# Rounding the output weights on ScalarE and taking the maximum ahead of the inversion in an attention stage

**Profile.** The page is one execution under the profiler, slowest core; times in us unless marked ns, Lnnn a source line. Parts: engine busy times, 40 slices in busy tenths (PEclk is TensorE's granted clock), DMA queues, the critical chain, the costliest instruction groups (busy, mean ns, idle before and its releaser), DMA issues. The chain is left out here.

```text
span 1174.2 us, 21658 instructions
## 1 busy us (share of the span) xinstructions
PE 1060.0 (90%) x7513; PEld 886.8 (76%) x7513; DVE 692.5 (59%) x1397; ACT 524.9 (45%) x1481; POOL 559.6 (48%) x774
## 2 busy tenths in 40 slices
PE   5998999999766999999999999996837999999995
PEld 5987778888555888888888888876726888888883
DVE  4686768663367688888888888855681222222221
ACT  4312221120166777777777777722332333333331
POOL 5442164354467666666666666620042444544442
PEclk9999999999979999999999999998958999999998
DMA  7843363527676947474757653059894788898885
GB/s 235 276 144 112 123 182 92 156 89 155 172 176 142 201 110 180 118 189 128 186 137 163 154 135 109 37 211 363 366 262 124 165 196 179 182 194 185 187 185 92
DMA packets 92286, 199.28 MB, mean 170 GB/s; under 512 B 8672, under 2 KB 50656, under 8 KB 90464
## 3 DMA queue, kind: packets, MB, share of 16 engines
q1 hardware_dynamic: 77888, 146.10, 44.1%
q0 software_dynamic: 13536, 49.29, 19.7%
q10 hardware_dynamic: 768, 2.62, 0.9%
HBM read 134.02 MB, written 63.96 MB: 169 GB/s over the span
## 5 line engine op out<-in xcount | busy, mean ns | idle before, releaser
L932 POOL TENSOR_SCALAR a_prob<-a_prob,a_inverse 128x256 f32<-128x256 f32 x512 | 239.9, 490 | 161.2 <-DVE a_inverse L944 161.2
L890 ACT ACTIVATE a_prob<-a_s,a_neg_max 128x256 f32<-128x256 f32 x512 | 236.1, 474 | 95.5 <-DVE a_neg_max L1016 94.1
L1016 DVE TENSOR_REDUCE a_neg_max<-a_s 128x4 f32<-128x1024 f32 x128 | 152.8, 1194 | 6.1 <-PE a_s L827 6.0
L1546 PE MATMUL e_g<-gu,e_x_t 128*128 x752 | 152.3, 356 | 2.2 <-ACT e_x_t L1591 2.2
L1546 PEld LDWEIGHTS e_g<-gu,e_x_t 128*128 128x128 f32 x752 | 140.5, 193 | 16.5 <-issue 16.1
L838 PE MATMUL a_t<-ident,a_prob 128*128 128x128 f32 x1024 | 136.0, 277 | 18.7 <-DVE a_prob_t L948 11.5
L838 PEld LDWEIGHTS a_t<-ident,a_prob 128*128 128x128 f32 x1024 | 115.9, 142 | 24.0 <-issue 23.8
L1516 POOL DMA_INDIRECT out<-e_y,kept_token x47 | 74.5, 1586 | 105.1 <-DMA out<-e_y,kept_token 71.2
L868 PE MATMUL a_o<-a_w_hi,a_c_hi 128*128 128x512 f32 x232 | 102.3, 441 | 4.5 <-DVE a_x L964 4.5
L552 PE MATMUL q_q<-rounded,q_w_hi 128*128 128x512 f32 (+1 forms) x256 | 102.8, 402 | 2.9 <-DVE q_x_lo L588 2.9
L890 ACT ACTIVATION_READ_ACCUMULATOR a_prob<-a_s,a_neg_max 128x1 f32 x512 | 104.0, 203 | 0.0
(11 more groups left out here) (209 smaller groups left out, 1996.8 us busy)
## 6 DMA issues: line engine op xcount, KB each, us to landing
rounded<-q_scr SPq DMA_DIRECT2D x128, 256.0 KB, 5.9
gu<-gu SPq DMA_DIRECT2D x8, 1792.0 KB, 16.8
kv_raw<-ctx_t SPq DMA_DIRECT2D x16, 512.0 KB, 7.2
space<-x SPq DMA_DIRECT2D x16, 512.0 KB, 5.8
q_scr<-q_q_hi SPq DMA_DIRECT2D x32, 256.0 KB, 2.6
q_scr<-q_q_lo SPq DMA_DIRECT2D x32, 256.0 KB, 3.2
rounded<-k_scr SPq DMA_DIRECT2D x32, 256.0 KB, 8.5
a_x<-x SPq DMA_DIRECT2D x8, 1024.0 KB, 7.6
```

Of the source, the lines that this page charges most:

```text
L890: e = act.activation(prob[:, n % RING, r, :], ps_s[n % 2][:, r, :], ACT.Exp, bias=neg_max[:, n % RING, r:r + 1], accum_out=total[:, n % RI ...
L932: e = pool.tensor_scalar(prob[:, n % RING, r, :], prob[:, n % RING, r, :], inverse[:, n % RING, r:r + 1], 1.0, ALU.mult, ALU.mult)
L1016: dve.tensor_reduce(neg_max[:, n % RING, :], ps_s[n % 2][:], AX.X, ALU.max, negate=True).then_inc(max_done, 1)
L1546: mm = pe.matmul(ps_g[par][:].rearrange("p a b -> p (a b)"), x_t[par][:, k, :], gu[:, k, bass.ds(e * G, G)], start=k == 0, stop=k == KC - 1)
```

**Timings so far.**

| what | value |
|---|---|
| time, median of 3 runs | 1175.69 us (1175.18 to 1175.74) |
| the profiled execution | 1175.9 us, span 1174.2 us |
| PE (TensorE matmul) busy | 1060.0 us, 90% |
| DVE (VectorE) busy | 692.5 us, 59% |
| ACT (ScalarE) busy | 524.9 us, 45% |
| POOL (GpSimd) busy | 559.6 us, 48% |

**Computes.**

```
x   = x + attention(layernorm(x), ctx)        # x, ctx: 8 batches x 256 tokens x 1024
x   = x + moe(layernorm(x))                   # 16 experts, inner width 112, 2 per token

# attention: 32 query heads, 8 key/value heads, head width 32, rotary positions
q, k, v = x @ Wq, ctx @ Wk, ctx @ Wv
q, k    = rope(q), rope(k)
probs   = softmax(q @ k.T / sqrt(32))         # 256 x 256 for each head and batch
out     = (probs @ v) @ Wo                    # Wo: 1024 x 1024
```

**Change tried.** In the first attention batch, ScalarE rounds each piece of the output weights to its high part, behind the exponentials of every second unit; VectorE did this before. The low parts stay where they were, four on GpSimd and four on VectorE. In all batches VectorE inverts the sums of unit n-1 after it has taken the maximum of unit n and copied the turned probabilities of unit n-3; before, it inverted ahead of both.

```
@@ scalar
+                def round_wo(c):
+
+                    act.wait_ge(w_in[c % QT], 16 * (c // QT + 1))
+                    act.copy(w_hi[:, c, :], x[:, c % QT, :]).then_inc(w_hi_done, 1)
+
                 for n in range(LAST + 1):
                     if T_LAG <= n < TOTAL + T_LAG:
                         copy_t(n - T_LAG)
                     if n < TOTAL:
                         exps(n)
+                    if n < UNITS and n % QT == 0:
+                        round_wo(n // QT)
                     if groups_after(n) is not None:
                         split(groups_after(n))
@@ vector
                 def split_wo(c):
 
-                    dve.wait_ge(w_in[c % QT], 16 * (c // QT + 1))
-                    dve.tensor_copy(w_hi[:, c, :], x[:, c % QT, :]).then_inc(w_hi_done, 1)
                     if c % 2 == 1:
                         dve.wait_ge(w_hi_done, c + 1)
                         dve.tensor_tensor(w_lo[:, c, :], x[:, c % QT, :], w_hi[:, c, :].bitcast(F32),
...
                 for n in range(LAST + 1):
                     b, u = n // UNITS, n % UNITS
-                    if 1 <= n <= TOTAL:
-                        invert(n - 1)
                     if n < TOTAL:
                         dve.wait_ge(s_ready, n + 1)
                         dve.tensor_reduce(neg_max[:, n % RING, :], ps_s[n % 2][:], AX.X, ALU.max,
                                           negate=True).then_inc(max_done, 1)
                     if T_LAG <= n < TOTAL + T_LAG:
                         copy_t(n - T_LAG)
+                    if 1 <= n <= TOTAL:
+                        invert(n - 1)
                     if groups_after(n) is not None:
                         take(groups_after(n))
```

**Outcome.** Run time stayed within half a per cent, down by 0.33%.

The changed kernel takes 1170.16 us (median of 6 runs, 1167.64 to 1172.86) against 1174.59 us of the kernel before (6 runs, 1172.1 to 1175.74): a ratio of 0.9967, 95% interval 0.9955 to 0.9978. That is 4.4 us less, faster by 0.33%, inside the predicted range, and a little over half of the 8 us that were forecast.

A forecast was written before the change was run, and what follows sets the result against it. Early attention was bound by a closed VectorE-ScalarE loop, then ScalarE; later batches by TensorE. Some 7 us at the start plus 1 us later gave 1175.7 - 8 = 1167.7 us, 8 times in 10 between 1163.5 and 1172.

The forecast's parts named there:

- closed loop of 3.3 us a unit: Attention before output products: maximum, exponentials and inversion wait on each other, 3.2 to 3.3 us a round; maximum first opens it.
- 54 us of ScalarE's work for 18 units: First 18 units: exponentials 34, copies 9, context roundings 1, weight roundings 10 us; against 63.3, up to 9 us go.
- price of at most 10 us on ScalarE: First attention batch: eight weight roundings that ScalarE takes over, at most 2 x 0.63 us each, 10 us.
- The 2 us taken off for starts that don't dovetail: First 18 units: 2 us off the gain of up to 9, for TensorE's slow start and GpSimd's low part blocking normalizations.
- the way to a slower kernel: Attention: late inversion and weight-load waits stall 128 units by 0.1 us each, start's gain lost; about 1189 us; slower 0.05.
- The 1 us expected from the later batches: Later attention batches: TensorE busy 51.9 of 53 us; loosening the loop returns part of the idle time, 1 us in all.
- a later inversion would cause no stall: Later batches: normalization falls about one more microsecond behind but is due three units later, so no stall expected.
- the first term: From the first maximum to unit 18's: some 7 us saved, up to 9 less 2 for starts that don't dovetail.
- the stages behind: Stages after attention: they move up whole, with no gain or loss of their own.

**Why the prediction was right in its direction and nearly twice too high.**

**The cause.** The measured 4.4 us come from the first 18 units of attention, which took 57.23 us instead of 63.28 in the profiles; some of that was lost again later. Most of it is due to the rounding of the output weights that left VectorE: with the rounding on ScalarE and VectorE's old order the kernel took 1170.49 us against 1173.52, 3.0 us less. The new order adds to this only with the rounding gone from VectorE: alone it took 1173.35 us, no gain. What it adds is 2.7 us of the stretch in single traces (59.90 to 57.23 us), of which about 1 us is lost again later; between the medians (1170.49 and 1170.16 us, or ratios of 0.9978 and 0.9967 to the kernel before) it is 0.3 to 1.4 us, and the intervals overlap.

**What was right.** The forecast was that the maximum, put ahead of the inversion, runs under the exponentials of the unit before, so that the closed loop of 3.3 us a unit at the start of attention opens and ScalarE's work sets the pace. The loop did open: in the changed kernel four undisturbed units take 12.0 us (3.0 us each, with two roundings in them) where the kernel before took 14.3. ScalarE is busy 11.7 of 12.0 us there, but GpSimd, its waits for VectorE among it, 11.8, so which of the two sets the pace is not shown. The forecast of 54 us of ScalarE's work for 18 units, 3.0 us a unit, is the pace that was measured.

**Which part of the change did it.** I took the order for the whole gain and the rounding's move for a price of at most 10 us on ScalarE. That step failed, as the times above show. The order alone gains nothing because of how VectorE's rounding meets GpSimd. In the old order it stood where GpSimd had no long operation under way and took 0.68 to 0.87 us; in the new order every second one meets GpSimd's low part of 2.4 us and takes 1.91 to 2.06 us, ahead of the next maximum. With that low part cut to 8 columns, and VectorE still rounding in the new order, the kernel took 1168.20 us against 1173.77, 5.6 us less, and the rounding 0.78 us; the old order with this cut was not measured, so the 5.6 us are not the order's alone. The Trainium skill (SBUF — State Buffer, "SBUF: two separate sides") says that VectorE and GpSimd share one pair of ports as an exclusive lock, held for a whole instruction. The trace agrees: in all four cases the rounding ends 0.54 or 0.55 us after GpSimd's low part, as if it had run only then. On ScalarE the rounding took 1.04 to 1.13 us each, 8.7 us in all, whatever GpSimd did. The clock may have a share beside it, which no experiment separates: with the new order alone TensorE's granted clock fell to 0.50 to 0.63 in every round of four units, and a gap between maxima was 4.4 to 5.1 us there, against 2.9 us in the changed kernel at a clock of 1.00.

**The 2 us taken off for starts that don't dovetail.** The size of the whole was close (7 us forecast, 6.05 in the profile), and that is in part luck. ScalarE's exponentials, copies and roundings add up to 54.7 us by their records, near the 54 forecast, but records overlap and it was busy for 49.4 us; so it stood idle for some 7.9 of the 57.23 us, where I had taken off 2. The causes that I named were TensorE's slow start and GpSimd's low part; the waits that I had left out were for loads. ScalarE stood 2.6 us for the third weight piece and TensorE 2.4 us for the queries of unit 16:

```profile
ACT a_w_hi L908 <- DMA a_x<-wo: 2.6, 1, 2.6
PE a_s L827 <- DMA rounded<-q_scr: 2.4, 1, 2.4
```

The kernel before had no such wait in this stretch: its slower pace hid the loads. I had waits for weight pieces in view only as part of the way to a slower kernel, with no price of their own, and the queries not at all. Their size varies from one execution to the next: the kernel with the old order from unit 18 on, the same up to there, waited 1.9 and 1.6 us and was 2.7 us faster to the maximum of unit 17. With four weight buffers alone the kernel stayed at 1170.73 us, as the piece still lay 11.5 us behind 2 MB of queries in a queue that moved 212 to 226 GB/s. With the weights also asked for ahead of those queries it took 1162.17 us against 1173.77. So, by the times, 7 us more were to be had than the change took, and the order of loads held them. Where they lay is only in part shown: the profiled execution of that kernel, its slowest, was only 0.9 us faster in the stretch than the changed kernel's, as it fell into a slower rhythm of 13.4 us for four units. The Trainium skill (DMA: Bandwidth & Descriptors, "Queues, rings and completion order") says that within one queue each DMA engine takes its descriptors in the order of issue; the 11.5 us behind the queries, with more buffers and no other change, agree.

**The 1 us expected from the later batches.** It came out as a loss of about 1 us in the two profiles (0.21 to the last maximum and 0.75 from there to the router), and of 1.4 us between the mean of the three traces with the old order there and the mean of the five with the new one. I wrote that the loop there ran just beside TensorE and that a later inversion would cause no stall. TensorE's old waits did shrink (6.3 us on two groups to 0.8), but a new one of 7.5 us came, for GpSimd's low part of the context, which is done later when the normalization ahead of it starts later. In all TensorE stood idle there for 5.8 to 6.3 us in the three traces with the old order and for 8.7 to 9.0 us in the five with the new one. A steady batch went from 55.27 to 55.36 us (and took 55.20 us in the trace with the rounding alone moved, whose code there is that of the kernel before). The way from the last maximum to the router is 43.70 to 44.15 us in the traces of the five kernels that keep the new order to the end, and 42.95 to 43.23 us in the three that don't. With the old order put back from unit 18 on, the wait of 7.5 us was gone and a batch took 55.20 us. The sizes are those of single traces; the times themselves (3.8 us below the kernel before in that run, 4.4 for the changed kernel) don't tell the two apart. Another 0.50 us in the stages behind attention is within what they differ by from trace to trace (366.70 to 368.62 us, the same code in all).

**The sum.** In the profile -6.05 + 0.96 + 0.50 us = -4.6 us, where -7 - 1 + 0 was forecast: the later batches, wrong in sign, make up 2.0 of the 3.4 us that are missing, the first term, where the load waits are, 0.95, and the stages behind 0.5. These are shares of two single traces, and the same code differed by up to 2.7 us between two.

**What to carry to other kernels.**

When a change opens a loop, list the transfers that its slower pace used to hide, and look at what lies ahead of each in its queue: a further buffer gave nothing here until the load was also asked for earlier. Moving an operation in VectorE's program also moves what it meets on GpSimd, so read its duration from both places, and try each half of a change alone before one of them gets the credit. Compare single profiles by stage, since an unchanged stage ahead may differ by more than the effect.

**What was not expected of the hardware.**

- The same rounding of 128 x 1024 on VectorE took 0.68 to 0.87 us in the kernel before, where it met at most one of GpSimd's short normalizations (0.48 us each, 0.92 to 0.98 where the rounding was ahead), and 2.06 us beside GpSimd's 2.4 us low part. A low part on VectorE, which reads two tiles, went from 1.21 to 1.33 us (rounding on ScalarE, old order) to 1.81 to 4.14 us in the changed kernel, the longest while GpSimd had its own low part and normalizations under way:

```profile
369.25 4.14 DVE L978 TENSOR_TENSOR a_w_lo<-a_x,a_w_hi 128x1024 fp32r<-128x1024 f32 x1
...
368.11 2.38 POOL L932 TENSOR_TENSOR a_w_lo<-a_x,a_w_hi 128x1024 fp32r<-128x1024 f32 x1
370.44 1.88 POOL L939 TENSOR_SCALAR a_prob<-a_prob,a_inverse 128x256 f32<-128x256 f32 x4
```

- The start of attention had two rhythms within one execution of the kernel that asks for its weights first, 11.9 and 13.4 us for four units; the slower one began in a stretch where TensorE's granted clock was 0.55 to 0.59. With VectorE still rounding in the new order the clock fell to 0.50 to 0.64 in each round of four as well (14.3 us, and 13.1 us with GpSimd's weight low parts cut); in the changed kernel, at 12.0 us, it stayed at 1.00 from 344 to 370 us. Which brings the other, the slower rhythm or the clock, is not shown.
- Executions of the kernel before lay within 1170.8 to 1175.9 us, and the stages ahead of attention alone differed by up to 4.8 us between the eight traces (319.64 to 324.45 us).
